# One column of edges in 64 fetched by SyncE with register row numbers, the rest gathered by GpSimd

## What was changed

In groups 19, 35, 51 ... 387 (24 groups) GpSimd gathers three columns and not four. The rows of the fourth column are fetched by SyncE over sixteen earlier groups: ahead of the store of each group it reads eight row numbers from SBUF into registers and issues eight transfers of one row of 512 bytes. The numbers of a column come onto one partition by a small transfer one column ahead. TensorE waits for both sources in these groups.

```diff
@@ -755,6 +755,20 @@
 
 SORT_ROUNDS = 47
 SEARCH_EVERY = 3
+SIDE_ROWS = 8
+SIDE_GROUPS = P // SIDE_ROWS
+SIDE_LEAD = 3
+
+
+def side_columns(s):
+
+
+    return {g: k for k, g in enumerate(range(SIDE_GROUPS + SIDE_LEAD, s.groups, SIDE_GROUPS))}
+
+
+def gathers_until(side, g):
+
+    return sum(J - (n in side) for n in range(g % CH, g + 1, CH))
 
 
 def between_groups(s, g):
@@ -810,6 +824,8 @@
         rows = sb("rows", [P, CH, J, D])
         hT = sb("hT", [P, 2, J, P])
         best = sb("best", [P, CH, J, H])
+        side, side_rows, side_numbers = side_columns(s), sb("side_rows", [P, 2, D]), sb("side_numbers", [1, 2, P], I32)
+        side_landed, numbers_landed = sems("side_landed", 2), sems("numbers_landed", 2)
         turned = [ctx.enter_context(nc.psum_tensor(f"e0_turned{k}", [P, J, P], F32)) for k in range(2)]
         z = [ctx.enter_context(nc.psum_tensor(f"e0_z{j}", [P, H], F32)) for j in range(J)]
         beside = ctx.enter_context(nc.psum_tensor("e0_beside", [P, 512], F32))
@@ -835,7 +851,7 @@
                 if g == first.groups:
                     pool.wait_ge(index_made, 1)
                 reach(pool, h_turned[ch], g // CH)
-                for j in range(J):
+                for j in range(J - (g in side)):
                     pool.indirect_dma_start(rows[:, ch, j, :], None, mem.h_dram,
                                             bass.IndirectOffsetOnAxis(mem.index[edges.n][:, c + j:c + j + 1], 0)
                                             ).then_inc(landed[ch], 16)
@@ -910,10 +926,13 @@
 
             def turn(g):
                 ch, k = g % CH, g % 2
-                pe.wait_ge(landed[ch], (g // CH + 1) * (16 * J))
+                pe.wait_ge(landed[ch], gathers_until(side, g) * 16)
+                if g in side:
+                    pe.wait_ge(side_landed[side[g] % 2], (side[g] // 2 + 1) * (16 * P))
                 reach(pe, hT_ready[k], g // 2)
                 for j in range(J):
-                    t = pe.transpose(turned[k][:, j, :], rows[:, ch, j, :], mem.ident)
+                    source = side_rows[:, side[g] % 2, :] if j == J - 1 and g in side else rows[:, ch, j, :]
+                    t = pe.transpose(turned[k][:, j, :], source, mem.ident)
                 t.then_inc(h_turned[ch], 1)
 
             def expand(g):
@@ -949,8 +968,42 @@
 
         @block.sync
         def _(sp):
+            def used_by(k):
+                return SIDE_GROUPS * (k + 1) + SIDE_LEAD
+
+            def take_numbers(k):
+
+                edges, c = column_of(used_by(k))
+                if edges is second:
+                    sp.wait_ge(index_made, 1)
+                sp.dma_start(side_numbers[0:1, k % 2, :], mem.index[edges.n][:, c + J - 1:c + J]
+                             ).then_inc(numbers_landed[k % 2], 16)
+
+            def fetch_side(g):
+
+                k, portion = g // SIDE_GROUPS, g % SIDE_GROUPS
+                if k >= len(side):
+                    return
+                if portion == 0:
+                    if k >= 2:
+                        before = used_by(k - 2)
+                        sp.wait_ge(h_turned[before % CH], before // CH + 1)
+                    sp.wait_ge(numbers_landed[k % 2], (k // 2 + 1) * 16)
+                    if k + 1 < len(side):
+                        take_numbers(k + 1)
+                p0 = portion * SIDE_ROWS
+                _, numbers = nc.values_load_multi_w_load_instructions(
+                    side_numbers[0:1, k % 2, p0:p0 + SIDE_ROWS], engines=(mybir.EngineType.SP,),
+                    min_val=0, max_val=s.nodes - 1,
+                    skip_runtime_bounds_check_because="a node's number, which the reference itself indexes with")
+                for i, number in enumerate(numbers):
+                    sp.dma_start(side_rows[p0 + i:p0 + i + 1, k % 2, :], mem.h_dram[bass.ds(number, 1), :]
+                                 ).then_inc(side_landed[k % 2], 16)
+
+            take_numbers(0)
             for g in range(s.groups):
                 ch, (edges, c) = g % CH, column_of(g)
+                fetch_side(g)
                 sp.wait_ge(scanned, (g + 1) * J)
                 sp.dma_start(run_rows(mem.best_dram[edges.n][0:edges.rows, :], edges.columns)[:, c * H:(c + J) * H],
                              best[:, ch].rearrange("p j h -> p (j h)")).then_inc(stored[ch], 16)
```

## The computation

```python
h = jnp.maximum(_layernorm(x, axis=-1), 0.0)
# layer 0
neighbors = input_matrix[edge_trg]
neighbors_repr = jax.nn.relu(neighbors @ fc_w + fc_b)
agg = jax.ops.segment_max(neighbors_repr, edge_src, num_segments=n_nodes)
agg = jnp.maximum(agg, 0.0)
x = x + jnp.concatenate([input_matrix, agg], axis=1) @ weights_matrix
# layer 1: messages relu([x[src], edge_attr] @ W_msg + b_msg), mean over dst, update, layernorm, relu
```

## Where the time went without the edit

| what | before |
|---|---|
| median of 3 runs | 4730.43 us (4727.28 to 4731.79) |
| the profiled execution | 4739.84 us, span 4737.9 us |
| PE busy | 3453.2 us (73%) |
| DVE busy | 2693.6 us (57%) |
| ACT busy | 1227.4 us (26%) |
| POOL busy | 3318.1 us (70%) |
| layer 0 gathers (L839) | x1564, 1524.9 us busy, 975 ns each, idle before 739.1 us, of it 476.6 us issue |
| DMA busy share, 1300 to 2100 us | 0.73, 261 to 263 GB/s |

### Its profile

The page is one execution under the profiler, slowest core; times in us unless marked ns, Lnnn a source line. Parts: engine busy times, 40 slices in busy tenths (PEclk is TensorE's granted clock), DMA queues, the critical chain, the costliest instruction groups (busy, mean ns, idle before and its releaser), DMA issues. The chain is left out here.

```text
span 4737.9 us, 59829 instructions
## 1 busy us (share of the span) xinstructions
PE 3453.2 (73%) x14260; PEld 2090.3 (44%) x14260; DVE 2693.6 (57%) x6082; ACT 1227.4 (26%) x3269; POOL 3318.1 (70%) x3452
## 2 busy tenths in 40 slices
PE   3468888888889999999677666666666666666644
PEld 2433444433344444444465444444444444444433
DVE  9878888888666666666565333333333333333337
ACT  6501111111112222222364222222222222222223
POOL 0057777777777777777575777777777777777765
PEclk8789999999999999999898888888888888888866
DMA  4046677767777777777686555555555555555534
GB/s 118 28 169 245 245 253 252 255 249 262 255 262 262 264 263 262 263 262 261 199 245 198 159 156 157 156 159 154 160 157 154 159 157 158 157 158 157 158 104 123
DMA packets 356627, 925.78 MB, mean 195 GB/s; under 512 B 82350, under 2 KB 136022, under 8 KB 306424
## 3 DMA queue, kind: packets, MB, share of 16 engines
q1 hardware_dynamic: 178376, 556.12, 31.8%
q0 software_dynamic: 119296, 264.20, 21.2%
q10 hardware_dynamic: 58800, 103.64, 6.5%
HBM read 383.83 MB, written 539.80 MB: 195 GB/s over the span
## 5 line engine op out<-in xcount | busy, mean ns | idle before, releaser
L839 POOL DMA_INDIRECT e_rows<-h_dram,index x1564 | 1524.9, 975 | 739.1 <-issue 476.6
L750 POOL DMA_INDIRECT e_rows<-message_dram,e_staged x1564 | 1480.4, 947 | 505.4 <-issue 448.9
L888 DVE SCALAR_TENSOR_TENSOR e_best<-e_best,mask,e_z 128x512 f32<-128x512 f32 x1564 | 1168.8, 747 | 526.6 <-PE e_z L924 427.5
L924 PE MATMUL e_z<-fc_w,e_hT 128*128 128x512 f32 x3128 | 1447.7, 605 | 0.1
L1114 PE MATMUL e_z<-e_rows,ident_wide 128*128 128x512 f32 x782 | 543.5, 784 | 509.3 <-DMA e_rows<-message_dram,e_staged 508.5
L924 PEld LDWEIGHTS e_z<-fc_w,e_hT 128*128 128x128 f32 x3128 | 573.9, 194 | 565.3 <-issue 484.1
L1174 DVE SCALAR_TENSOR_TENSOR e_total<-e_total,mask,e_message 128x128 f32<-128x128 f32 x1564 | 542.8, 347 | 273.9 <-ACT e_message L1144 101.3
L945 ACT COPY e_hT<-e_turned 128x512 f32<-128x512 f32 x391 | 229.1, 586 | 1674.3 <-PE e_turned L916 1651.0
L743 DVE COPY e_staged<-index 128x4 int32 (+1 forms) x392 | 74.4, 190 | 983.9 <-PE e_z L1117 980.6
L1117 PEld LDWEIGHTS e_z<-wm_attr,e_attrT 128*128 128x128 f32 x3128 | 507.1, 230 | 258.2 <-issue 258.2
L1144 ACT ACTIVATE e_message<-e_z 128x512 f32<-128x512 f32 x391 | 227.6, 582 | 1070.4 <-PE e_z L1117 1066.4
(11 more groups left out here) (171 smaller groups left out, 2489.9 us busy)
## 6 DMA issues: line engine op xcount, KB each, us to landing
best_dram<-e_best SPq DMA_DIRECT2D x391, 1024.0 KB
result_dram<-e_total ACTq DMA_DIRECT2D x391, 256.0 KB
e_attr<-in_edge_attr_dram SPq DMA_DIRECT2D x391, 224.0 KB
e_rows<-h_dram,index POOLq DMA_INDIRECT x1564
e_rows<-message_dram,e_staged POOLq DMA_INDIRECT x1564
e_attr<-in_edge_attr_dram SPq DMA_DIRECT2D x391, 30.0 KB
h_dram<-h SPq DMA_DIRECT2D x14, 448.0 KB
after_own<-own_dram SPq DMA_DIRECT2D x14, 448.0 KB
```

The costliest lines, as they stand in the source:

```text
L750: pool.indirect_dma_start(rows[:, ch, j, :], None, table, bass.IndirectOffsetOnAxis(staged[:, ch, j:j + 1], 0)).then_inc(landed[ch], 16)
L839: pool.indirect_dma_start(rows[:, ch, j, :], None, mem.h_dram, bass.IndirectOffsetOnAxis(mem.index[edges.n][:, c + j:c + j + 1], 0)).then_ ...
L888: dve.scalar_tensor_tensor(best[:, ch, j, :], state, mem.mask[edges.n][:, c + j:c + j + 1], z[j][:], ALU.add, ALU.max).then_inc(scanned, 1)
L924: pe.matmul(z[j][:], hT[:, k, j, :], mem.fc_w[:], start=True, stop=True).then_inc(z_ready[j], 1)
```

## On the chip

Change in run time: +3.4%.

The changed kernel takes 4891.84 us (4889.29 to 4893.36) where the kernel before takes 4731.11 us in the same comparison: 160.7 us more, ratio 1.034 with a 95% interval of 1.0323 to 1.0356. The prediction was 4702 us, faster.

What follows compares the result with a forecast made beforehand. GpSimd's rate of issuing gathers was taken as the bound. Saving 24 gathers at 1.28 us takes 31 us off the kernel before (4731.11 us), with SyncE's added work taken to fit: 4702 us, range 4690 to 4830.

Steps and rivals of the forecast that it cites:

- The step that failed: SyncE, 384 groups: 3.6 us for eight rows and store in a 5.1 us period, 1.5 us left for register reads; fits.
- The first, the row: SyncE's one-row transfer: 0.23 us plus 0.18 us gap, 0.41 us each, 3.3 us for eight.
- The second, the register load: SyncE reading eight numbers into registers per group: no price known, taken to fit in the 1.5 us left.
- GpSimd set the pace before: GpSimd's gather issue rate bounds the kernel where the change acts: 1.28 us a gather over layer 0.
- Leaving out 24 gathers: GpSimd, layer 0: 24 of 1564 gathers go, all on the path, 24 x 1.28 = 31 us saved.
- TensorE followed: TensorE should follow: the saving asks 0.08 us per group of its 0.8 us of waiting.
- The path to a slower kernel: SyncE: register loads of 0.25 us or more make 5.6 us a group; stores set the pace, about 4920 us; slower 0.32.
- The likeliest case: Whole kernel: faster by over 0.2%, chance 0.60, with 4702 us predicted.
- The 3072 small transfers: Follow-up rival, DMA engines: small transfers slow the stores; about 4890 us expected with fixed row numbers; no chance given.
- the lead: Follow-up rival, TensorE: some 8 us wait each sixteenth group for lack of lead; about 4700 us with more; no chance given.

## Afterwards

### Why the prediction was wrong

**What sets the end.** The main cause of the loss is SyncE's time per group. In the changed kernel it needs 5.56 us a group (0.35 us of store, a register load of 1.11 us with some 0.26 us around it, about 3.75 us for eight rows, and 0.07 us for the transfer of numbers, which comes once in sixteen groups), and the four gathers that set the pace before need 5.12 us. Since SyncE also issues the stores of results, VectorE stands for full result buffers (365.6 us), and 384 x 0.44 us = 169 us comes near the measured 161 us. The stores themselves show it: from the first to the last of layer 0 the kernel before took 1995.8 us (283.2 to 2279.0) and the changed kernel 2151.8 us (282.4 to 2434.2), 156 us more. Two runs beside a kernel before of 4729.78 us bear it out. With the register loads left out but every transfer kept (of the same rows again and again), the kernel took 4701.33 us, 28 us faster than before; with four rows beside each group instead of eight it took 4718.07 us, 12 us faster.

**The step that failed.** The prediction put SyncE's work at 3.3 us for eight rows and 0.3 us for the store, saw 1.5 us of a 5.1 us period left for reading eight numbers into registers, and took that to fit. It does not fit, for two terms. The first, the row, was mis-sized: the prediction added the 0.23 us of a one-partition transfer in layer 1 to the 0.18 us gap ahead of it, behind a transfer of 15 partitions, and called the sum of 0.41 us a row, while consecutive rows start 0.50 us apart ((3.70 - 0.23) / 7). The rows of layer 1 that said so were there: their transfers also start 0.51 us apart. From the first of eight rows to the store are 3.75 us, not 3.3 us, and the store is 0.35 us, so that about 1.0 us was left and not 1.5 us. The second, the register load, no row of before had priced, and it was taken to fit without a figure: it takes 1.11 us, with the gaps around it 1.37 us. That is 0.37 us too much, and with 0.07 us for the transfer of numbers it is the 0.44 us a group that the kernel lost.

**What a register load costs.** Eight numbers have a median of 1.108 us and four of 0.492 us, so the four more cost 0.15 us each. The Trainium skill (DMA: Bandwidth & Descriptors, Latency and other measured facts) puts the floor of a `tensor_load` at about 600 ns; the load of four lies under that here, and the measurement decides. The Trainium skill (Runtime: NRT & Kernel Launch, Instruction fetch mechanics) has about 200 ns a register for loads from HBM; the loads here are from SBUF, and their medians come to 139 ns a register for eight and 123 ns for four.

**What was right, and by luck.** GpSimd set the pace before, at 1.28 us a gather. Leaving out 24 gathers was foretold to be worth 31 us; where SyncE had time, it was nearly that: 26 us with the rows at fixed addresses and no register loads (4703.69 against 4729.78 us), 28 us with the registers loaded once, and TensorE followed. The path to a slower kernel was also named, stores that set the pace through the four result buffers, at 5.6 us of SyncE a group and about 4920 us, with a chance of 0.32. That the 5.6 us are so near the measured 5.56 us is luck. They stood on a register load of 0.25 us or more for each number, 2.0 us for eight, where the load took 1.11 us, 0.14 us for each, and 1.37 us with its gaps; rows that were 0.45 us dearer than foretold made up for most of the difference. The likeliest case was put on the wrong side, and the range, up to 4830 us, ended short of 4892 us.

**What it was not.** The 3072 small transfers cost the DMA engines nothing that shows in the time: with all of them at fixed addresses the kernel was 26 us faster than before. Those rows lay one behind the other, and no run had all 3072 transfers of scattered rows without the loads; the kernel with four rows beside each group fetched 1536 scattered ones and was 12 us faster than before. Nor was it the lead: TensorE's 8 us wait for the fetched rows in every sixteenth group looks like the cause, but with five groups more of lead that wait was gone, VectorE's wait for stores had grown from 222.0 to 344.5 us in the same stretch of 900 us, SyncE's rounds of sixteen groups took 88.8 us as against 88.9 us, and the kernel took 4863.84 us, still 134 us slower than before.

### What to carry to other kernels

A queue that is idle for 94% of a stage, as SyncE was in layer 0 before, still has a budget: write down its time per group, loads, issues and gaps together, and compare it with the period of the engine that sets the pace, before giving it work in every group. Price an issue by the distance between the starts of two of them and not by the length of one record. And where a store shares that queue, its buffers turn a small overrun into a wait of the whole pipeline, so a wait further on, as TensorE's here, may be only where the overrun comes to light.

### What the runs showed that was not expected

A one-row transfer takes SyncE about 0.5 us whether its address is in a register or fixed: eight take 3.70 us in the changed kernel and 3.69 us in the one with fixed addresses. The two register instructions ahead of each in the changed kernel, 37 and 29 ns, do not add to it; with fixed addresses there are none.

After TensorE's 8 us wait for the fetched rows, once in sixteen groups, its clock is lower for a while. The windows of the changed kernel show it before and behind one such wait (window, length, busy time of PE, PEld, DVE, ACT and POOL, then the granted clock, DMA share, GB/s):

```profile
1500.00:1514.00 14.00, 12.60 (x40) 5.86 (x39) 8.88 (x17) 2.43 (x8) 10.65 (x12) 1.00 0.71 254
1522.90:1529.60 6.70, 6.65 (x14) 3.23 (x15) 2.24 (x3) 1.22 (x4) 3.78 (x4) 0.61 0.52 190
1530.00:1560.00 30.00, 30.00 (x104) 15.02 (x103) 20.50 (x35) 7.25 (x22) 22.07 (x24) 1.00 0.71 253
```

A mean of 0.61 in the group behind the wait is the lower level, 1.2 GHz, for most of it, where the stretches around it have the upper, 2.4 GHz; the eight multiplications took 5.71 us there and 3.60 us later. This did not set the pace: in the kernel with five groups more of lead the granted clock was 0.99 from 1400 to 2250 us, against 0.94 in the changed kernel, and SyncE's round took the same 88.8 us.
